# Expert hidden tiles turned in 32x32 blocks on VectorE, with the first weights' columns taken in four runs of 128

### Which function is being tuned?

```
E = 32; K = 2; CF = 1.2; D = 512; F = 2048          # T = 1024 tokens
C = int(math.ceil(T * K / E * CF))                  # 77 places per expert
xe = jnp.zeros((E, C, D), x.dtype).at[flat_e, pos_d].add(x_rep, mode='drop')
he = jax.nn.gelu(jnp.einsum('ecd,edf->ecf', xe, w1) + b1[:, None, :], approximate=False)
ye = jnp.einsum('ecf,efd->ecd', he, w2) + b2[:, None, :]
```

### What does the change do?

The hidden tile is no longer transposed on PE. VectorE transposes the whole 128x512 tile h_sb in blocks of 32x32 into hT, waits for its own result (a new semaphore hT_raw in place of hT_ps), and adds the bias in place in SBUF. A block transposition leaves a block in the group of 32 partitions where it was. So the columns of w1 are distributed otherwise: column group n now takes, of each quarter a of the 2048 columns, the n-th run of 128, and the moving operand of a hidden matmul is four runs of 128 columns with a step of 512. ScalarE's copy sorts the columns within each run of 128. The second product takes the stationary operand in another order of the indices. turned is gone, and hidden waits for ScalarE's copy of the expert before. VectorE's order becomes: result_out(e - 2), the three tiles of transposition and add, parts_out(e - 1, 0 to 2).

```diff
@@ ScalarE
             def hidden_out(e):
                 for t in range(ST):
                     act.wait_ge(h_ps, ST * e + (t + 1))
-                    act.activation(h_sb[:, t, :].rearrange("p (c f) -> p c f", c=HB),
-                                   ps[:, t, :].rearrange("p (f c) -> p c f", c=HB), ACT.Copy).then_inc(h_out, 1)
+                    act.activation(h_sb[:, t, :].rearrange("p (a c f) -> p a c f", a=HB, c=HB),
+                                   ps[:, t, :].rearrange("p (a f c) -> p a c f", a=HB, c=HB), ACT.Copy
+                                   ).then_inc(h_out, 1)
@@ VectorE
                 for t in range(ST):
-                    dve.wait_ge(hT_ps, ST * e + (t + 1))
-                    TT(hT[s][:, t].rearrange("p c (n u) -> p c n u", n=HB),
-                       ps[:, t, :].rearrange("p (c n u) -> p c n u", c=HB, n=HB),
-                       bc(b.unsqueeze(3), P, HB, HB, T), ALU.add).then_inc(hb_rdy, 1)
+                    dve.wait_ge(h_out, ST * e + (t + 1))
+                    dve.transpose(hT[s][:, t].rearrange("p n u -> p (n u)"), h_sb[:, t, :]).then_inc(hT_raw, 1)
+                    dve.wait_ge(hT_raw, ST * e + (t + 1))
+                    h4 = hT[s][:, t].rearrange("p n (c u) -> p n c u", c=HB)
+                    TT(h4, h4, bc(b.rearrange("p c n -> p n c").unsqueeze(3), P, HB, HB, T), ALU.add
+                       ).then_inc(hb_rdy, 1)
...
                     if not (isinstance(e, int) and e == 1):
                         result_out(e - 2, s, i - 1)
-                    parts_out(e - 1, 0)
-                    parts_out(e - 1, 1)
                 biased(e, s)
                 if not first:
-                    parts_out(e - 1, 2)
+                    for t in range(ST):
+                        parts_out(e - 1, t)
@@ TensorE
-                wait(pe, hb_rdy, ST * e + (t + 1 - ST))
+                wait(pe, h_out, ST * e + (t + 1 - ST))
+                w1_c = w1_sb[s].rearrange("p k (a n f) -> p k n a f", a=HB, n=HB)
                 for k in range(KD):
                     for n in range(HB):
-                        ins = pe.matmul(ps[q4[n], t, :], xeT[s][:, k, q4[t]], w1_sb[s][:, k, n * D:(n + 1) * D],
+                        ins = pe.matmul(ps[q4[n], t, :], xeT[s][:, k, q4[t]], w1_c[:, k, n],
                                         start=(k == 0), stop=(k == KD - 1))
                 ins.then_inc(h_ps, 1)
-
-            def turned(e):
-                for t in range(ST):
-                    pe.wait_ge(h_out, ST * e + (t + 1))
-                    for c in range(HB):
-                        ins = pe.transpose(ps[:, t, chunk(c)], h_sb[:, t, chunk(c)], id_sb)
-                    ins.then_inc(hT_ps, 1)
...
                 for c in range(HB):
                     for n in range(HB):
-                        ins = pe.matmul(ps[q4[n], ST + t, :], hT[s][:, t, c, q4[n]], w2_sb[s][:, n * HB + c, :],
+                        ins = pe.matmul(ps[q4[n], ST + t, :], hT[s][:, t, n, q4[c]], w2_sb[s][:, n * HB + c, :],
                                         start=(c == 0), stop=(c == HB - 1))
...
                     result(e - 1, 1 - s, ip, 1)
-                turned(e)
                 if not first:
                     result(e - 1, 1 - s, ip, 2)
```

More of the change, by code:

```diff
@@ L259, in perceiver_kernel @@
             "w1_in", "w2_in", "b2_in", "xe_in", "y_stored"))
-        xeT_ps, xeT_rdy, h_ps, h_out, hT_ps, hb_rdy, hT_rdy, y_ps, yp_out, fold_ps, y_rdy = (sem(n) for n in (
-            "xeT_ps", "xeT_rdy", "h_ps", "h_out", "hT_ps", "hb_rdy", "hT_rdy", "y_ps", "yp_out", "fold_ps", "y_rdy"))
+        xeT_ps, xeT_rdy, h_ps, h_out, hT_raw, hb_rdy, hT_rdy, y_ps, yp_out, fold_ps, y_rdy = (sem(n) for n in (
+            "xeT_ps", "xeT_rdy", "h_ps", "h_out", "hT_raw", "hb_rdy", "hT_rdy", "y_ps", "yp_out", "fold_ps", "y_rdy"))
         b1_ps, xe_first = sem("b1_ps"), sem("xe_first")
```

### What did one profiled run look like?

How to read it: one execution, slowest core, us unless ns; L and a number is a source line. 1 busy time by engine, 2 the same in 40 slices (tenths; PEclk the granted TensorE clock), 3 DMA queues, 4 the chain that set the end, 5 groups by cost and what they waited for, 6 DMA issues and landing times.

```text
span 2010.7 us, 36272 instructions
## 1 busy us (share of the span) xinstructions
PE 1916.5 (95%) x15676; PEld 972.7 (48%) x15676; DVE 701.6 (35%) x1536; ACT 553.2 (28%) x1122; POOL 203.6 (10%) x184
## 2 busy tenths in 40 slices
PE   5999779999999999999998999999999999999977
PEld 2444543333333333333345666565656666575643
DVE  4777832111111211111124433433343233434323
ACT  1444212222222222222112233332333333342321
POOL 2333130000000000000002100100000010100000
PEclk9999879999999999999999999999999999999988
DMA  9653369999999999999873220000000000000000
GB/s 369 227 209 125 129 250 379 397 383 388 387 375 379 378 367 372 379 376 375 351 291 102 77 82 22 27 19 21 22 27 12 27 22 22 18 21 27 12 1 11
DMA packets 86247, 374.88 MB, mean 186 GB/s; under 512 B 7796, under 2 KB 25716, under 8 KB 53384
## 3 DMA queue, kind: packets, MB, share of 16 engines
q1 hardware_dynamic: 79368, 355.40, 46.3%
q0 software_dynamic: 6784, 18.09, 2.6%
HBM read 357.73 MB, written 16.45 MB: 186 GB/s over the span
## 4 chain that ended last, share of the span: by engine, by line
PE 90%; DVE 3%; ACT 3%; issue 2%; DMA 1%; POOL 1%; POOLq 0%; DVEq 0%; SPq 0%; ACTq 0%
PE ps L1379 41%; PE ps L1582 17%; PE ps L1564 16%; PE ps L1789 3%; PE ps L1572 2%; PE ps L1684 1%; PE ps L1590 1%; PE ps L1443 1%; ACT arena L708 1%; DMA arena<-xe_rows 1%; PE ps L1669 1%; PE ps L1710 1%; PE ps L1553 1%; PE ps L1427 1%; PE ps L1389 1%
## 5 line engine op out<-in xcount | busy, mean ns | idle before, releaser
L1379 PE MATMUL ps<-arena 128*128 128x512 f32 (+3 forms) x3120 | 884.8, 439 | 31.4 <-ACT arena L708 10.4
L1379 PEld LDWEIGHTS ps<-arena 128*128 128x128 f32 x3120 | 524.9, 192 | 354.0 <-issue 280.0
L1582 PE MATMUL ps<-arena 128*32 128x512 f32 x3072 | 373.6, 594 | 0.0
L1564 PE MATMUL ps<-arena 128*32 128x512 f32 x3072 | 363.9, 596 | 0.7 <-DVE arena L1169 0.6
L555 POOL TENSOR_TENSOR arena<-arena 128x1 f32<-128x1 f32 (+3 forms) x80 | 134.8, 1684 | 989.7 <-DVE arena L947 525.7
L1176 DVE COPY arena<-ps 128x512 f32<-128x512 f32 x96 | 66.4, 692 | 482.8 <-PE ps L1582 482.8
L1564 PEld LDWEIGHTS ps<-arena 128*32 128x32 f32 x3072 | 109.3, 109 | 226.0 <-issue 225.2
L1582 PEld LDWEIGHTS ps<-arena 128*32 128x32 f32 x3072 | 100.3, 109 | 198.2 <-issue 195.7
L817 ACT ACTIVATE arena<-ps 128x512 f32<-128x512 f32 x96 | 57.3, 597 | 353.0 <-PE ps L1564 353.0
L847 ACT ACTIVATE arena<-ps,arena 128x257 f32<-128x257 f32 x128 | 60.7, 477 | 203.4 <-PE ps L1379 203.4
L823 ACT ACTIVATE arena<-arena 128x512 f32<-128x512 f32 x96 | 58.3, 630 | 127.2 <-DVE arena L1183 127.2
(11 more groups left out here) (199 smaller groups left out, 1332.8 us busy)
## 6 DMA issues: line engine op xcount, KB each, us to landing
arena<-in_w SPq DMA_DIRECT2D x64, 4096.0 KB, 13.9
arena<-in_ctxT SPq DMA_DIRECT2D x8, 2056.0 KB, 7.9
arena<-in_ctxT SPq DMA_DIRECT2D x32, 514.0 KB, 3.8
arena<-in_ctx SPq DMA_DIRECT2D x8, 2048.0 KB
xe_rows<-arena SPq DMA_DIRECT2D x8, 616.0 KB
arena<-in_b POOLq DMA_DIRECT2D x32, 154.0 KB, 7.6
y_rows<-arena POOLq DMA_DIRECT2D x32, 154.0 KB, 6.3
arena<-xe_rows SPq DMA_DIRECT2D x30, 154.0 KB
```

The lines of the kernel that those rows point to most:

```text
L1379: ins = pe.matmul(dst, lhsT, rhs, start=(n == 0), stop=(n == len(pairs) - 1))
L1564: ins = pe.matmul(ps[q4[n], t, :], xeT[s][:, k, q4[t]], w1_sb[s][:, k, n * D:(n + 1) * D], start=(k == 0), stop=(k == KD - 1))
L1582: ins = pe.matmul(ps[q4[n], ST + t, :], hT[s][:, t, c, q4[n]], w2_sb[s][:, n * HB + c, :], start=(c == 0), stop=(c == HB - 1))
```

### What were the times without the change?

| | us |
|---|---|
| median of three runs | 2018.74 (2014.12 to 2021.51) |
| the profiled execution | 2012.3 |
| its span, first to last instruction | 2010.7 |
| PE busy in the span | 1916.5 (95%) |
| VectorE (DVE) busy | 701.6 (35%) |
| ScalarE (ACT) busy | 553.2 (28%) |
| GpSimd (POOL) busy | 203.6 (10%) |
| moved by DMA | 374.88 MB, 186 GB/s over the span |

### What was expected?

PE bounds the kernel (95% busy), with transfers nearly full in the experts' stage. 27.4 us at the last rows plus 3.2 behind them, 31 in sum, gives 1981.3 profiled; plus 6.4, 1988 us. Range 1977 to 2000 (0.75), eight-in-ten 1970 to 2006.

### What happened to the run time?

The kernel now needs 1.5% less time.

The changed kernel takes 1990.0 us (median of four runs, 1984.85 to 1993.03) against 2019.2 us before. The ratio is 0.9854, with a 95% interval of 0.9832 to 0.9875: 29 us less. The profiled execution has a span of 1991.4 us.

A forecast was written before the change was run, and what follows sets the result against it.

The forecast's parts named there:

- The mechanism and the forecast: Experts' stage: PE loses its transposes but meets the transfer queue at the rows from about expert 3; 1988 us.
- PE's side: Experts' stage: twelve transposes cost PE 1.58 us per expert; without them its period falls from 23.63 to 22.05.
- the runs: Hidden matmuls' moving operand in four runs of 128 columns: 1 ns more each, 0.1 us per expert.
- The queue's side: Experts' transfers: a queue that never rests needs 22.73 us per expert, 0.68 above PE's new period.
- The spare of the other transfers: Second weights and next stage's loads: issued and landing early enough that PE would not wait on them.
- VectorE: 96 block transposes at 0.71 us, adds 0.69, self-waits 0.1 each; about a third busy, off the path.
- A: Experts' stage: the queue can go at 22.0 us or faster, so the full 51 us come, 1968; chance 0.08.
- B: Hidden matmuls: runs of 128 break the stream; at 26 ns each 29 us slower, 2048; chance 0.07.
- C: Experts' stage: each expert's new wait drops PE's granted clock; 25 us slower, 2043; chance 0.04.
- D: Never-resting queue slows to 23.5 us or more per expert, 2010 to 2018; sign: landings over 22.9 apart; chance 0.05.
- E: Result tiles: PE waits on the new chain, so the transposes' time isn't freed; time as now; chance 0.01.

The follow-up runs named there:

- the additional 154 KB: Changed kernel with one more 154 KB transfer per expert, the second bias again into unused space, issued from GpSimd's queue: 2017.7 us, ratio 0.9995.
- the kernel with fewer bytes: Changed kernel with a quarter of the second weights not transferred from expert 2 on, PE work unchanged: 1977.1 us, ratio 0.9784.
- the kernel before with the same cut: Kernel before the change, with a quarter of the second weights not transferred from expert 2 on: 2019.9 us, ratio 1.0005.
- the experiment with the runs alone: Kernel before, with only the first weights' columns taken in four runs of 128, PE transposes kept: 2023.9 us, ratio 1.0015.

### Why was the prediction right, step by step?

**The mechanism and the forecast** (1988 against 1990.0): right. PE's gain is cut off by the transfer queue, at the rows, from about the third expert on. In the trace, PE waits on the rows at nearly every expert from 2 on. The rows of expert 4 were expected to land 74.6 us after the first rows were turned (362.56 - 288.00); they were turned 369.66 - 295.06 = 74.6 us after them. That the time was met within 2 us is in part luck, as the queue's side below shows.

**PE's side.** Predicted 1.58 us per expert for the transposes and 22.05 for the rest, with 0.1 for the runs; measured 1.59, 22.09 and 0.05. The price taken from the gap between two result tiles was the true one, although the transposes' own busy time is 1.53. The wait was put at about 0.7 us per expert and some 20 us in all; the profile names 28 of 12.9 us in all, since the queue's period lies only 0.51 above PE's and not 0.68.

**The queue's side.** Predicted 22.73 per expert from landings in the melting backlog; measured 22.60. Over 27 experts that is 3.5 us. The rows of expert 31 were turned 979.75 - 295.06 = 684.7 us after the first rows, against 715.7 before: 31.0 us sooner, predicted 27.4. Behind that point came 3.1 us more, predicted 3.2. The stage's gain was mis-sized only by this term, 34.1 instead of 30.6. The medians gained 29, 5 less than the stage, and so the forecast of the whole came out closer than its sum. Where these 5 us went isn't shown: the first and last stages of single profiles differ by more, on lines that the change doesn't touch. The 0.13 us by which 22.73 missed is also less than the spread of the queue's period from trace to trace.

**The spare of the other transfers.** It held: no wait on the second weights, and none on the next stage's loads. The landing of the first weights rose from 12.7 to 25.3 us (medians behind 560 us), as foreseen.

**VectorE.** 708 ns per transposition (713 predicted), 693 per add (0.69), busy 29% of 600 to 700 us (about a third predicted), no wait of PE's behind it. Its wait for its own result, put at 0.1 us each, left it idle for 4.8 us over 96, 0.05 each.

**The rivals.** A (PE-bound) fell, and the kernel with fewer bytes shows what it would have given, 1977 rather than the 1968 estimated: 32 x 1.58 counted in full was 8 us too much in the medians, while the stage itself, 1007.45 - 295.61 = 711.8 us in that kernel against the 757.7 of the kernel before with the same cut, is 46 us shorter. B (broken stream) fell by the experiment with the runs alone. C (clock) fell for 0.7 us waits; the clock was seen to fall behind waits of 2.05 us and more, but there the queue set the pace. D fell: never resting, the queue held 22.60. In two of the other traces with the same bytes it needed 22.95 and 22.98, just over the 22.9 named as D's sign, but far from D's 23.5. But the additional 154 KB, with a period of 23.75, show how near it was. E fell: the freed time is there. The Trainium skill's 358 GB/s ("DMA: Bandwidth & Descriptors", Where 436 GB/s comes from) is again below what the trace has, 394 GB/s over 100 us.

### What carries over to other kernels?

When an engine is 100% busy and the DMA share beside it is above 0.9, take the queue's own period from landings in a stretch with a backlog, and set it against the engine's new period; the gain ends at the larger of the two. Then look at which transfer the engine meets first: it may be a small one behind a large one in the same queue, wanted earlier than it. Once transfers are the bound, how soon the queue starts and which transfer the engine meets are worth more than further engine work, and small additional transfers are not free. Such a lead is spent, not kept: compare the landings' period with the engine's to see for how many rounds it lasts.

### What wasn't expected of the hardware

A transfer of 154 KB, one row of 2 KB read for 77 partitions, cost 1.15 us of a full queue from GpSimd, and (24.66 - 22.60) = 2.1 us per expert from SP, where its bytes give 0.40. PE's granted clock stayed at 1.00 with a wait of up to 0.7 us in every 22.6 us; behind single waits of 2.05 to 2.30 us it stayed in some cases and fell in others, and it fell behind the waits of 2.83, 3.24 and 3.30 us. A break in the matmul's moving operand, four runs of 128 float32 columns instead of 512 in one, costs 0.6 ns per matmul. The same transfers, in a queue that never rests, took 22.57 to 22.98 us per expert from one trace to another.
